# Attention scores on 32-row tiles instead of a block-diagonal query copy, with the batch loop written out

## What was changed

`qblk`, its memsets and the DMA copies into it go. Queries lie in two buffers `qs[0]`, `qs[1]`, and score and shifted matmuls read only the 32 rows of one head from `qs` and `ks`. A step is now one head over all 256 queries: two score matmuls (one for each half of the queries) and, per shifted step, two shifted matmuls of 256 columns instead of one of 512. Score and shifted matmuls of a step are issued alternately, the shifted ones on the rows of head `i ^ 2`, behind the waits of both. Products run once per group of four heads (8 matmuls) instead of once per half of the keys (4 matmuls), at steps 5, 9 and 13 and in step 1 of the next window. The values are copied by one instruction instead of two. The middle batches 2 to 5 are no longer in a hardware loop.

```diff
-        qs = tmp("qs", [P, HG, S], F32R)
+        qs = [tmp(f"qs{i}", [P, HG, S], F32R) for i in range(2)]
-        qblk = [tmp(f"qblk{i}", [P, HG, HB, S], F32R) for i in range(2)]
-        STEPS = [(g, t, ip) for g in range(HG) for t in range(TB) for ip in range(2)]
+        STEPS = [(g, i) for g in range(HG) for i in range(HB)]
+        SHIFTED = [(g, i ^ 2) for g, i in STEPS]
...
-            for b in (0, 1):
+            for b in range(B + 2):
                 window(b, b % 2)
-            with eng.Fori(0, (B - 4) // 2) as turn:
-                window(2 * turn + 2, 0, True)
-                window(2 * turn + 3, 1, True)
-            for b in range(B - 2, B + 2):
-                window(b, b % 2)
...
-                def queries(b, half, par):
-                    sp.wait_ge(s["qs"], 2 * b + half + 1)
-                    for i in range(HB):
-                        ...
-                        sp.dma_start(qblk[par][r, g, i, :].bitcast(F32), qs[r, g, :].bitcast(F32)).then_inc(s[f"qblk{half}"], 16)
...
-                    for t in range(TB):
-                        nc.vector.tensor_copy(vaug[par][:, t, :, 0:DK], ma[:, S + t * P:S + (t + 1) * P].rearrange("p (h k) -> p h k", k=DK)).then_inc(s["v"], 1)
+                    nc.vector.tensor_copy(vaug[par][:, :, :, 0:DK].rearrange("p t h k -> p (t h) k"),
+                                          ma[:, S:2 * S].rearrange("p (t k) -> p t k", k=DK)).then_inc(s["v"], 1)
...
-                            nc.vector.tensor_reduce(mx[:, qt, g, 2 * ip:2 * ip + 2], ring[k % 2][:, :, :], AX.X, ALU.max).then_inc(s["max"], 1)
+                            nc.vector.tensor_reduce(mx[:, :, g, i], ring[k % 2][:, :, :], AX.X, ALU.max).then_inc(s["max"], 1)
...
-                    if ip == 0:
-                        need(act, s["pv"], CHUNKS * b + k // 2 - 3)
-                    nc.scalar.activation(pt[:, g % 2, nt, 2 * ip:2 * ip + 2, :], st[k % 2][:, :, :], ACT.Exp,
+                    if k % HB == 0:
+                        need(act, s["pv"], HG * b + g - 1)
+                    nc.scalar.activation(pt[:, g % 2, :, i, :], st[k % 2][:, :, :], ACT.Exp,
...
-                    for a in range(2):
-                        last = nc.tensor.matmul(ring[k % 2][:, a, :], qblk[par][:, g, 2 * ip + a, qt * P:(qt + 1) * P],
-                                                ks[par][:, g, :], start=True, stop=True)
+                def scores(b, k, par, qt):
+                    g, i = STEPS[k]
+                    r = stack_of(i)
+                    return nc.tensor.matmul(ring[k % 2][:, qt, :], qs[par][r, g, qt * P:(qt + 1) * P], ks[par][r, g, :],
+                                            start=True, stop=True)
...
-                    nc.tensor.matmul(st[k % 2][:, :, :].rearrange("p a n -> p (a n)"), ks[par][:, g, nt * P:(nt + 1) * P],
-                                     qblk[par][:, g, 2 * ip:2 * ip + 2, :].rearrange("p a n -> p (a n)"),
-                                     start=True, stop=True).then_inc(s["st_ps"], 1)
+                def shifted(b, k, par, nt):
+                    g, i = SHIFTED[k]
+                    r = stack_of(i)
+                    return nc.tensor.matmul(st[k % 2][:, nt, :], ks[par][r, g, nt * P:(nt + 1) * P], qs[par][r, g, :],
+                                            start=True, stop=True)
...
+                def both(b, k, par, front, back, nxt):
+                    if front:
+                        scores_free(b, k, nxt)
+                    if back and SHIFTS[k]:
+                        shifted_free(b - 1, SHIFTS[k][0], SHIFTS[k][-1])
+                    for half in range(TB):
+                        if front:
+                            last = scores(b, k, par, half)
+                            if half == TB - 1:
+                                last.then_inc(s["s_ps"], 1)
+                        for n in SHIFTS[k] if back else ():
+                            last = shifted(b - 1, n, 1 - par, half)
+                            if half == TB - 1:
+                                last.then_inc(s["st_ps"], 1)
...
+                def products(b, g, par):
+                    pe.wait_ge(s["pt"], 16 * b + HB * (g + 1))
...
-                        if front:
-                            scores(b, k, par, nxt)
-                        for n in SHIFTS[k]:
-                            if back:
-                                shifted(b - 1, n, 1 - par)
+                        both(b, k, par, front, back, nxt)
...
-                        if back and k >= 3 and k % 2 == 1:
-                            products(b - 1, (k - 3) // 2, 1 - par)
+                        if back and k in (5, 9, 13):
+                            products(b - 1, k // 4 - 1, 1 - par)
```

More of the change, by code:

```diff
@@ L330, in attention @@
                  ["ht_ps", "ht", "ht_hi", "ht_lo", "v_ps", "v", "qk_ps", "qk_hs", "qs", "ks", "max",
-                  "qblk0", "qblk1", "s_ps", "nm_hi", "nm", "mt_ps", "mt", "mblk0", "mblk1", "st_ps", "pt", "pv", "us", "ut_ps", "rec", "o",
-                  "ot_ps", "ots", "xo", "x1", "zero0", "zero1", "vinit", "vone"], own)
+                  "s_ps", "nm_hi", "nm", "mt_ps", "mt", "mblk0", "mblk1", "st_ps", "pt", "pv", "us", "ut_ps", "rec", "o",
+                  "ot_ps", "ots", "xo", "x1", "vinit", "vone"], own)
         later = sems("w", ["tr", "hi", "lo", "sh_ps", "sh", "sh_lo", "sq", "ss", "sn", "snm", "sr", "slot_n", "slot_ps", "se_t",
@@ L340, in attention @@
                  (T["wqkv"], "L1_attn_Wqkv"), (w1, "L1_ffn_w1")]
-        STEPS = [(g, t, ip) for g in range(HG) for t in range(TB) for ip in range(2)]
+        STEPS = [(g, i) for g in range(HG) for i in range(HB)]
+        SHIFTED = [(g, i ^ 2) for g, i in STEPS]
         HALF = len(STEPS) // 2
-        CHUNKS = HG * TB
         SHIFTS = [[], [0, 1], [], [2, 3]] + [[k] for k in range(4, 8)] + [[], [8, 9]] + [[k] for k in range(10, 16)]
@@ L355, in windows, with stack_of @@
         def windows(eng, window):
-            for b in (0, 1):
+            for b in range(B + 2):
                 window(b, b % 2)
-            with eng.Fori(0, (B - 4) // 2) as turn:
-                window(2 * turn + 2, 0, True)
-                window(2 * turn + 3, 1, True)
-            for b in range(B - 2, B + 2):
-                window(b, b % 2)
+        def stack_of(i):
+            return slice(i * STACK, (i + 1) * STACK)
         def parts(b, inner):
@@ L384, in _ @@
                 norm_pool_rstd(nc, pool, s, "n", TB, T, N, 1)
-                nc.gpsimd.memset(qblk[1][:, :, :, :].bitcast(F32), 0.0).then_inc(s["zero1"], 1)
                 low(1)
@@ L400, in _ @@
             def _(sp):
-                def queries(b, half, par):
-                    sp.wait_ge(s["qs"], 2 * b + half + 1)
-                    for i in range(HB):
-                        r = slice(i * STACK, (i + 1) * STACK)
-                        g = slice(2 * half, 2 * half + 2)
-                        sp.dma_start(qblk[par][r, g, i, :].bitcast(F32), qs[r, g, :].bitcast(F32)).then_inc(s[f"qblk{half}"], 16)
                 def maxima(b, half, par):
@@ L413, in maxima @@
                         r = i * STACK + M_ROW
-                        sp.dma_start(qblk[par][r:r + 2, 2 * half:2 * half + 2, i, :].bitcast(F32),
+                        sp.dma_start(qs[par][r:r + 2, 2 * half:2 * half + 2, :].bitcast(F32),
                                      mt[half][2 * i:2 * i + 2, :, :]).then_inc(s[f"mblk{half}"], 16)
@@ L422, in window @@
                     front, back, tail, nxt = parts(b, inner)
-                    if front:
-                        queries(b, 1, par)
                     if back:
@@ L427, in window @@
                     if isinstance(b, int) and b == B:
-                        sp.wait_ge(s["pv"], CHUNKS * (B - 1))
+                        sp.wait_ge(s["pv"], HG * (B - 1))
                         sp.dma_start(raw[3], A["L0_ffn_expert_up"].rearrange("(p e) i d -> (e i) p d", e=2)[:, EP // 2:EP, :]
@@ L437, in window @@
                         gates_onto(2, L1F, T["gb"])
[L438 to L441, removed]
                     if front:
@@ L448, in _ @@
                     sp.dma_start(dst[:, :], A[name]).then_inc(loads["weights"], 16)
-                sp.wait_ge(s["zero0"], 1)
-                queries(0, 0, 0)
                 sp.dma_start(T["wln"][:, :], A["L1_attn_Wln"]).then_inc(loads["rows"], 16)
@@ L469, in stack @@
                     dve.wait_ge(s["qk_hs"], 4 * b + j + 1)
-                    dst, name = ((qs, "qs"), (ks[par], "ks"))[kind]
+                    dst, name = ((qs[par], "qs"), (ks[par], "ks"))[kind]
                     g = 2 * half
                     if kind == 0:
-                        need(dve, s[f"qblk{half}"], 16 * HB * b)
                         need(dve, s["st_ps"], 16 * (b - 2) + HALF * (half + 1))
@@ L483, in values @@
                         dve.wait_ge(s["vone"], b + 1)
-                    need(dve, s["pv"], CHUNKS * (b - 1))
-                    for t in range(TB):
```

(49 more changed lines are left out.)

## The computation

```python
h = _layernorm(x) * (1 + ca) + sa
Q = einsum('bsd,hdk->hbsk', h, W_query)      # K, V in the same way
scores = norm * einsum('hbqk,hbnk->hbqn', Q, K)
attn = softmax(scores, axis=-1)
heads = einsum('hbqn,hbnv->hbqv', attn, V)
x = x + ga * einsum('hbqv,hve->bqe', heads, W_out)
```

## The kernel as it stood

| | us |
|---|---|
| median of 3 runs | 657.71 |
| the profiled execution's own time | 658.27 |
| its span in the profile | 656.5 |
| PE busy | 550.2 (84%) |
| DVE busy | 407.9 (62%) |
| ACT busy | 312.8 (48%) |
| POOL busy | 147.7 (22%) |

### Its profile

How to read it: one execution, slowest core, us unless ns; L and a number is a source line. 1 busy time by engine, 2 the same in 40 slices (tenths; PEclk the granted TensorE clock), 3 DMA queues, 4 the chain that set the end, 5 groups by cost and what they waited for, 6 DMA issues and landing times. The chain is left out here.

```text
span 656.5 us, 9987 instructions
## 1 busy us (share of the span) xinstructions
PE 550.2 (84%) x3306; PEld 427.3 (65%) x3306; DVE 407.9 (62%) x1098; ACT 312.8 (48%) x533; POOL 147.7 (22%) x171
## 2 busy tenths in 40 slices
PE   0567999999998867979999999877855799999995
PEld 0555566566665545867877778646654688888874
DVE  0566778777876847587687766635654355555541
ACT  1214666666666643644745654323311355445542
POOL 1240000000000003545446455621221011000100
PEclk9998999999999978999999999957955699999999
DMA  9331111101010300000000000000000000000002
GB/s 219 77 81 30 24 30 24 34 18 33 19 35 28 104 17 0 1 0 1 0 1 1 0 1 1 1 0 0 1 0 1 0 1 1 0 0 1 1 1 64
DMA packets 26014, 14.04 MB, mean 21 GB/s; under 512 B 12571, under 2 KB 24693, under 8 KB 25973
## 3 DMA queue, kind: packets, MB, share of 16 engines
q1 hardware_dynamic: 19202, 13.32, 7.9%
q10 hardware_dynamic: 6770, 0.20, 0.6%
HBM read 8.00 MB, written 1.06 MB: 14 GB/s over the span
## 5 line engine op out<-in xcount | busy, mean ns | idle before, releaser
L963 POOL TENSOR_TENSOR e_aw_lo<-e_aw,e_aw_hi 128x512 fp32r<-128x512 f32 x68 | 88.4, 1306 | 67.3 <-ACT e_aw_hi L1114 67.1
L579 DVE TENSOR_REDUCE a_mx<-a_ring 128x2 f32<-128x512 f32 x128 | 85.8, 688 | 26.8 <-PE a_ring L742 26.3
L635 ACT ACTIVATE a_pt<-a_st 128x512 f32<-128x512 f32 x128 | 70.5, 594 | 42.3 <-PE a_st L766 42.0
L742 PE MATMUL a_ring<-a_ks,a_qblk 128*128 128x256 f32 x256 | 62.7, 332 | 15.3 <-DVE a_qs L476 6.6
L1041 DVE TENSOR_TENSOR e_su<-e_sg,e_u 128x512 f32<-128x512 f32 x68 | 46.5, 684 | 38.3 <-PE e_u L1172 23.9
L1109 ACT ACTIVATE e_sg<-e_g 128x512 f32<-128x512 f32 x68 | 40.4, 594 | 53.6 <-PE e_g L1172 53.4
L742 PEld LDWEIGHTS a_ring<-a_ks,a_qblk 128*128 128x128 f32 x256 | 42.1, 200 | 36.6 <-DVE a_qs L476 13.2
L1114 ACT ACTIVATE e_aw_hi<-e_aw 128x512 fp32r<-128x512 f32 x68 | 42.4, 627 | 25.8 <-DVE e_aw L1050 24.1
L1050 DVE TENSOR_TENSOR e_aw<-e_su,e_w 128x512 f32<-128x512 f32 x64 | 44.0, 689 | 8.6 <-PE e_w L1181 1.7
L766 PE MATMUL a_st<-a_qblk,a_ks 128*128 128x512 f32 x128 | 48.2, 409 | 1.1 <-DMA a_qblk<-a_mt 1.1
L62 POOL TENSOR_TENSOR veps<-mv,eps 128x2 f32<-128x2 f32 (+1 forms) x24 | 5.6, 233 | 166.3 <-DVE mv L56 166.2
(11 more groups left out here) (318 smaller groups left out, 1283.7 us busy)
## 6 DMA issues: line engine op xcount, KB each, us to landing
a_qblk<-a_qs SPq DMA_DIRECT2D x64, 64.0 KB, 2.0
a_qblk<-a_mt SPq DMA_DIRECT2D x64, 4.0 KB
out_dram<-x SPq DMA_DIRECT2D x1, 896.0 KB, 6.1
p_wmod<-in_L_wmod_dram SPq DMA_DIRECT2D x2, 384.0 KB
wln_b<-n_L_ffn_expert_gate_dram SPq DMA_DIRECT2D x1, 512.0 KB, 10.6
raw<-n_L_ffn_expert_gate_dram SPq DMA_DIRECT2D x1, 512.0 KB, 8.3
gb<-in_L_ffn_expert_up_dram SPq DMA_DIRECT2D x1, 512.0 KB, 8.2
down<-n_L_ffn_expert_down_dram SPq DMA_DIRECT2D x1, 512.0 KB, 7.6
```

The costliest lines, as they stand in the source:

```text
L579: nc.vector.tensor_reduce(mx[:, qt, g, 2 * ip:2 * ip + 2], ring[k % 2][:, :, :], AX.X, ALU.max).then_inc(s["max"], 1)
L635: nc.scalar.activation(pt[:, g % 2, nt, 2 * ip:2 * ip + 2, :], st[k % 2][:, :, :], ACT.Exp, scale=ATTN_SCALE).then_inc(s["pt"], 1)
L742: last = nc.tensor.matmul(ring[k % 2][:, a, :], qblk[par][:, g, 2 * ip + a, qt * P:(qt + 1) * P], ks[par][:, g, :], start=True, stop=True)
L963: nc.gpsimd.tensor_tensor(aw_lo[:, n % HL, :], aw[:, n % AW, :], aw_hi[:, n % HL, :].bitcast(F32), ALU.subtract).then_inc(s["aw_lo"], 1)
```

## A guess before measuring

TensorE was taken to bound the attention stage, with VectorE taking over after the change. The sum was 657.7 - 15 (ring wait) - 3 (earlier first score) + 3 (larger product groups) = 642.7, about 643 us, 80% between 628 and 664.

## On the chip

New time over old: 1.0126, so slower.

The changed kernel takes 665.28 us (median of 4 runs, 662.46 to 668.61) against 657.22 us before: ratio 1.0126, 95% interval 1.0065 to 1.0187. It is about 8 us slower; the forecast was 643 us. The profiled execution took 667.7 us with a span of 665.9 us; its mean granted clock of TensorE is 0.882, before it was 0.937.

A forecast was written before the change was run, and what follows sets the result against it.

The forecast's parts named there:

- the gain of the steady windows: Attention-stage windows: two thirds of VectorE's 22.6 us wait for the ring the scores fill was to go, 15 us in all.
- score and shifted matmuls on different row strips to overlap: Steady window: alternating 32-row score and shifted matmuls were to run in overlapping pairs; no row of before showed this.
- A step was to fall: TensorE in a steady window: a step down to about 0.3 us, shedding 4 us of work a window.
- VectorE as the limit: Steady window: VectorE takes over from TensorE with 17 us of work, so a window ends near 19.5 to 20 us.
- The first score: Start of attention: no wait for the block-diagonal copy, so about 3 of the 3.71 us gap before the first reduction go.
- Products in groups of double size: Attention windows: longer stretches in which no score is fed, costing about 3 us back.
- The strongest way to a slower end: Eight windows: granted clock at mean 0.72 adds 2.2 us each, less 3 at the start, about 672 us; slower 0.17.

## Afterwards

### Why the prediction was wrong

The forecast was 643 us, 15 us less than before; the kernel took 665.28 us, 8 us more than before. The main cause of the outcome is TensorE's granted clock in the drain, the last two windows, in which no scores run beside the shifted matmuls. There the clock fell from 0.97 to 0.67 and the stage grew from 31.9 to 42.7 us. With only the 32 shifted matmuls of that stage read over 128 rows, the changed kernel took 654.73 us, level with before or a little less (ratio 0.9971, 0.9943 to 1.0000). With 128 rows everywhere it took 655.61 us, and with those 32 matmuls alone put back on 32 rows 664.30 us; of the 7.1 us that the drain grew by then, 6.5 lie in the two stretches at the lower clock level.

The drain explains why the kernel is slower than before. It does not explain the whole miss: with the drain put right, 654.73 us is still 12 us above the forecast. Most of that part is the gain of the steady windows, which came far smaller than forecast.

Point by point:

- The forecast took TensorE to bound the steady window, and score and shifted matmuls on different row strips to overlap. The overlap is real: a score and a shifted matmul start within 0.01 us of each other. The Trainium skill ("TensorE: Matmul & The Clock Gate", section "Part 3: Packing small matmuls — row/col tiling") says that tiles of the array can run matmuls concurrently, and the trace agrees; its figure of 3.07 times for four row tiles is shown by no run here.
- A step was to fall from 0.55 to about 0.3 us, and a window to shed 4 us of TensorE work. This term was mis-sized. The 0.55 us was the dearer kind of step: the scores of the next one took 0.24 us (121.71 to 121.95) and not 0.32. The new step took 0.43 us, and the transposes behind it held the next score back for 0.53 us, where with 128 rows they held it for 0.35 (132.84 to 133.19). Step and transposes together took 0.96 us on 32 rows (137.17 to 138.13), 0.93 us on 128 rows in the same order (132.26 to 133.19), and 0.93 us in the kernel before (138.28 to 139.21). Ten of the 16 steps of a window have work on 128 rows right behind them, so the switches eat much of what the overlap gives. TensorE's busy time in a steady window fell from 20.17 to 18.44 us, by 1.7 us and not by 4.
- Steady windows were to end near 19.5 to 20 us with VectorE as the limit, two thirds of VectorE's ring wait were to go, 15 us in all. The windows ended at 20.35 us at the full clock (123.47, 143.82, 164.17), against 21.33 us in the kernel with 128 rows and about 21.5 us before. So 32 rows are worth 1.0 us a window and everything else in the change 0.1 to 0.2. VectorE did not take over: it was busy 16.65 us of the 20.35, TensorE 18.44. Over windows 2 to 7, three of which still lost time to the clock (0.92, 0.92 and 0.91), 3.5 us were left. VectorE's ring wait fell there from 18.6 to 16.2 us, and over the whole stage it rose from 22.6 to 25.2 us.
- The first score was to start about 3 us earlier without the copy into the block-diagonal buffer. Right: 2.6 us (32.7 for 35.3 us).
- Products in groups of double size were to give 3 us back. This was not measured alone. With 128 rows everywhere and the new order the drain was 1.5 us longer than before, and the steady window no longer.
- The strongest way to a slower end was a lower granted clock: about 672 us, with a chance of 0.17 for slower. A lower clock is what happened, but not where it was priced. The forecast spread it evenly over eight windows at an assumed mean of 0.72. In fact the steady windows, where most matmuls have a partner, mostly kept the full clock (0.96), while the first two windows (3.5 us longer) and the drain (0.67, 10.8 us longer) lost it. That its 672 us lie near the measured 665 is luck. The forecast's own sum put the drain and the first windows at nothing, though in window 0 and in the drain the 32-row matmuls have no partner to overlap with and so only the cost of the new form.

So two steps of the prediction failed. The path: it looked only at the window where score and shifted matmul meet, and gave the clock a small chance instead of asking in which stages the new form stands alone; the drain cost 10.8 us. And the cost: the 15 us for the steady windows, of which 3.5 came.

What stays open: whether the clock answers to the rows themselves or to the gaps that a switch of row count leaves in TensorE. When each of the 32 matmuls was preceded by one of 128 rows, the clock in the drain was 0.60 all the same, with many more switches and the time at 685.05 us; preceded by one of 32 rows, without more switches, it was 0.63. The loss in the first two windows goes with the row count too: from the first score to window 2 they took 46.5 to 48.8 us in four kernels with 32 rows there, and 42.7 and 43.3 us in two with 128 rows, whatever the drain had. How much of that is the clock and how much the switches was not separated. It is why the changed kernel with its drain on 128 rows is no better than 128 rows everywhere: it gains 4.9 us in windows 2 to 7 (121.3 for 126.2), and loses 3.8 in the first windows (46.4 for 42.6) and 1.0 in the drain (34.5 for 33.5).

### What to carry to other kernels

Price a tiled matmul together with its neighbours: if work on all 128 rows stands between the small matmuls, measure step plus switch, not the small matmuls alone. Then go through the stages at both ends of a software pipeline, where the partner that should overlap is missing (here they cost 3.5 and 10.8 us), and ask what the new form does to TensorE's clock there. Read the granted clock by stage on both kernels: a stage whose instructions all became longer, with the same chain, points to the clock. Compare busy time per window and not per microsecond when the window itself changes its length.

### What the runs showed of the hardware

- Two matmuls on different row strips start together (both at 137.17 us in the changed kernel), and four do when two steps follow each other with nothing between them (121.17, 121.17, 121.18 and 121.19), but changing between 32 and 128 rows costs: 0.31 us from matmul to matmul in turn, 0.12 us without a change (256 columns, full clock; the two kernels with added matmuls in the drain).
- Thirty-two matmuls of 256 columns decided the clock of a whole stage: 0.95 over 33.5 us with them on 128 rows, 0.74 over 40.5 us with them on 32 rows, nothing else in the kernel changed.
- The busier TensorE did not have the higher clock: 53.5 of 59.8 us busy at 0.60 in the drain with matmuls of 128 and 32 rows in turn, 22.8 of 33.5 us at 0.95 in the drain on 128 rows. Part of it is the lower clock itself, which makes the instructions longer (four transposes 1.12 us for 0.66).
- The granted clock of the profile can read too high early in a trace. In the kernel before it reads 1.00 at 37 us, while the projection matmuls there stand 0.21 us apart, as at the lower level:

```profile
37.26 0.42 PE L722 MATMUL a_ring<-a_ht_lo,wqk_hi 128*128 128x256 f32 x1
37.48 0.41 PE L723 MATMUL a_ring<-a_ht_hi,wqk_lo 128*128 128x256 f32 x1
...
135.66 0.28 PE L722 MATMUL a_ring<-a_ht_lo,wqk_hi 128*128 128x256 f32 x1
135.77 0.28 PE L723 MATMUL a_ring<-a_ht_hi,wqk_lo 128*128 128x256 f32 x1
```

At the full level the same pair is 0.11 us apart (135.66, 135.77). In the changed kernel matmuls stand 0.21 us apart around 59 us as well, and there the clock does read 0.50. So the figures for windows 0 and 1 above, 0.96 before and 0.61 after, overstate the fall; the stage lengths do not depend on them. The 0.96 and 0.88 of the kernels with 128 rows in these windows are too high in the same way.
